# Moving routing, send, exponentials and residual to other steps of a fused attention and expert kernel's rounds

## What was changed

The work stays the same; its places in a round change. Routing, which was interleaved with the first normalization in step 0 of the next round, follows the logits in step 11. The maxima are taken for each head (steps 1 and 2), the differences in step 2, the exponentials in step 3 (was 4), the sums in step 4, and the quotients alone in step 6. The send, which was interleaved with the statistics of the residual in step 5, stands alone in step 4. Output bias goes from step 1 to 3, the residual sum from 4 to 5, its statistics from 5 to 6, the expert input from 7 to 8. The places of the rows move from bank_c to bank_b and a step earlier; GpSimd's second root follows the dispatch.

```diff
-        ps_place = bank_c[:, 0:ROW_TILES * EXPERTS]
-        ps_total = bank_c[:, 128:128 + EXPERTS]
+        ps_place = bank_b[:, 0:ROW_TILES * EXPERTS]
+        ps_total = bank_b[:, 128:128 + EXPERTS]
...
-                if has(i, 2):
-                    root(1, i - 2)
                 if tiles and not (isinstance(m, int) and m == 0):
                     send_back(m - 1, 3)
                 if has(i, 2):
-                    root(2, i - 2)
+                    root(1, i - 2)
                 if has(i, 3) and not last_round(i):
                     dispatch(i - 3, 1 - par)
                 if has(i, 2):
+                    root(2, i - 2)
...
-                after_exp = m < GROUPS_IN_ROUNDS and (n, k) in ((1, 2), (2, 0))
+                after_exp = m < GROUPS_IN_ROUNDS and (n, k) in ((1, 1), (1, 2))
                 if after_exp:
                     hidden_in(K - 2, (k + 1) % 3)
-                early = m < GROUPS_IN_ROUNDS
-                if k == 0 and j >= 2 and not (early and n == 2):
+                if k == 0 and j >= 2:
                     weighted_out(m if n >= 2 else m - 1, (n + 2) % GROUP)
-                if early and (n, k) == (1, 2):
-                    weighted_out(m, 0)
...
-                    if p == (0 if last_round(i) else 4) and has(i, 3):
+                    if p == (0 if last_round(i) else 3) and has(i, 3):
                         act.wait_ge(s_gap, i - 2)
                         act.activation(gap_exp[:, :], gap[:, :], ACT.Exp).then_inc(s_gexp, 1)
-                    if p == 4 and has(i, 1):
+                    if p == 3 and has(i, 1):
                         act.wait_ge(s_sub, i)
                         act.activation(probs[:, :], probs[:, :], ACT.Exp).then_inc(s_exp, 1)
-                    if p == (6 if runs_tiles(m) else 4) and has(i, 0):
+                    if p == (5 if runs_tiles(m) else 4) and has(i, 0):
...
-                    if p == 8 and has(i, 2):
+                    if p == 10 and has(i, 2):
                         act.wait_ge(s_xf, i - 1)
...
-                if p == (0 if last_round(i) else 2) and has(i, 3):
+                if p == (0 if last_round(i) else 1) and has(i, 3):
...
-                        wait(pe, s_s, 2 * i)
+                        wait(pe, s_s, 2 * i - 1)
...
+                    if p == 4 and has(i, 3):
+                        wait(pe, s_placed, i - 2)
                     if p == 5 and has(i, 1):
                         wait(pe, s_s, 2 * i)
-                    if p == 5 and has(i, 3):
-                        wait(pe, s_placed, i - 2)
...
-            def softmax_maxima(i, link):
-                dve.wait_ge(s_s, 2 * i)
-                link(dve.tensor_scalar(probs[:, :], probs[:, :], SCALE_BF16, None, ALU.mult))
-                p4 = probs[:, :].rearrange("p (u n) -> p u n", u=4)
-                link(dve.tensor_reduce(sm_max[:, :], p4, AX.X, ALU.max))
+            def softmax_maxima(i, h, link):
+                dve.wait_ge(s_s, 2 * i - 1 + h)
+                p2 = probs[:, h * 2 * SEQ:(h + 1) * 2 * SEQ]
+                link(dve.tensor_scalar(p2, p2, SCALE_BF16, None, ALU.mult))
+                link(dve.tensor_reduce(sm_max[:, 2 * h:2 * h + 2], p2.rearrange("p (u n) -> p u n", u=2), AX.X, ALU.max))
...
-            def normed_and_route(i, par, link, mark, need):
...
+            def normed(i, link):
...
+            def route(par, mark, need):
...
-            def residual_stats_and_send(i, par, link, mark, need):
...
+            def send_early(i, par, mark, need):
...
-                    if p == 0 and (has(i, 0) or has(i, 3)):
...
-                        normed_and_route(i, other, link0, mark3, need3)
...
-                    if p == 1 and has(i, 2):
-                        output_bias(i, link2)
+                    if p == 0 and has(i, 0):
...
+                        normed(i, link0)
+                    if p == 1 and has(i, 1):
+                        softmax_maxima(i, 0, link5)
                     if p == 2 and has(i, 1):
-                        softmax_maxima(i, link5)
-                    if p == 3 and has(i, 1):
+                        softmax_maxima(i, 1, link5)
                         softmax_differences()
-                    if p == (0 if last_round(i) else 3) and has(i, 3):
+                    if p == (0 if last_round(i) else 2) and has(i, 3):
                         places(i, link4)
-                    if p == 4 and has(i, 2):
-                        residual_sum(i, par, pair, link2, pick)
-                    if p == 5:
-                        residual_stats_and_send(i, other, link2, mark4, need4)
...
-                    if p == 6 and has(i, 1):
-                        softmax_quotients(i, link5, pick)
...
-                    if p == 7 and has(i, 2):
-                        expert_input(i, par, pair, link2, pick)
...
+                    if p == 3 and has(i, 2):
+                        output_bias(i, link2)
+                    if p == 4 and has(i, 3) and not last_round(i):
+                        send_early(i, other, mark4, need4)
+                    if p == 4 and has(i, 1):
+                        softmax_sums(i, link5)
...
+                    if p == 5 and has(i, 2):
+                        residual_sum(i, par, pair, link2, pick)
+                    if p == 6 and has(i, 1):
+                        softmax_quotients(pick)
...
+                    if p == 6 and has(i, 2):
+                        norm_stats(link2, 2, rows(x1))
+                    if p == 7 and has(i, 0):
+                        projection(i, par, 0)
+                    if p == 7:
+                        for k_ in range(8, 13):
+                            pick(k_)
                     if p == 8 and has(i, 1):
...
-                    if p == 8 and has(i, 0):
-                        projection(i, par, 0)
-                    if p == 9 and has(i, 0):
+                    if p == 8 and has(i, 2):
+                        expert_input(i, par, pair, link2)
...
+                    if p == 9 and has(i, -1):
+                        batch_in(i + 1, other, pair + 1 if par == 0 else pair + 2, link1)
+                    if p == 10 and has(i, 0):
                         projection(i, par, 1)
                         values(i, par)
...
-                    if p == 10 and has(i, -1):
-                        batch_in(i + 1, other, pair + 1 if par == 0 else pair + 2, link1)
                     if p == 11 and has(i, 2):
                         logits_in(i, link3)
+                        route(par, mark3, need3)
```

More of the change, by code:

```diff
@@ L1088, in softmax_differences, with softmax_sums @@
                 ins.then_inc(s_sub, 1)
-            def softmax_quotients(i, link, pick):
+            def softmax_sums(i, link):
                 dve.wait_ge(s_exp, i)
@@ L1095, in softmax_quotients @@
                 link(dve.reciprocal(sm_inv[:, :], sm_sum[:, :]))
+            def softmax_quotients(pick):
+                p4 = probs[:, :].rearrange("p (u n) -> p u n", u=4)
                 for u in range(4):
@@ L1098, in softmax_quotients @@
                     if u < 3:
-                        pick(6 + u)
+                        pick(5 + u)
                 ins.then_inc(s_p, 1)
@@ L1147, in residual_sum, with expert_input @@
                 dve.wait_ge(s_x1, i - 1)
-            def expert_input(i, par, pair, link, pick):
+            def expert_input(i, par, pair, link):
                 wait(dve, s_sent[par], 16 * ROW_TILES * TOP_K * (pair - 1))
@@ L1155, in expert_input @@
                 dve.tensor_scalar(o[:, 0, :], x[:, 0, :], ln_mean[:, 2, 0:1], None, ALU.subtract)
-                pick(9)
                 link(dve.tensor_scalar(o[:, 1, :], x[:, 1, :], ln_mean[:, 2, 1:2], None, ALU.subtract))
-                pick(10)
                 dve.tensor_scalar(pay[:, 0, :], o[:, 0, :], ln_inv[:, 2, 0:1], None, ALU.mult)
-                pick(11)
                 dve.tensor_scalar(pay[:, TOP_K, :], o[:, 1, :], ln_inv[:, 2, 1:2], None, ALU.mult).then_inc(s_xf, 1)
-                pick(12)
             def logits_in(i, link):
@@ L1166, in logits_in @@
                 link(dve.tensor_copy(logits[:, :, :], ps_logits.rearrange("p (t e) -> p t e", t=ROW_TILES)))
-            def normed_and_route(i, par, link, mark, need):
-                norm_due, route_due = has(i, 0), has(i, 3)
+            def normed(i, link):
                 x, xc = rows(x_in), rows(xn)
[L1172 to L1210, removed]
@@ new lines, in normed @@
+                dve.wait_ge(s_root[0], i + 1)
+                dve.reciprocal(ln_inv[:, 0, :], ln_std[:, 0, :]).then_inc(c_inv, 1)
+                dve.tensor_scalar(xc[:, 0, :], x[:, 0, :], ln_mean[:, 0, 0:1], None, ALU.subtract)
+                link(dve.tensor_scalar(xc[:, 1, :], x[:, 1, :], ln_mean[:, 0, 1:2], None, ALU.subtract))
+                dve.wait_ge(c_inv, i + 1)
+                dve.tensor_scalar(xc[:, 0, :], xc[:, 0, :], ln_inv[:, 0, 0:1], None, ALU.mult)
```

(104 more changed lines are left out.)

## The program it belongs to

```python
x = L0_attn_base                                   # (16, 256, 256), bf16
x = x + layernorm(attention(layernorm(x)))         # 2 heads of 128, relu on q, k, v and y
x = x + layernorm(experts(layernorm(x)))

def attention(x):
    q, k, v = relu(x @ Wq.T + bq), relu(x @ Wk.T + bk), relu(x @ Wv.T + bv)   # then split into heads
    attn = softmax((q @ k.T) / sqrt(128))
    return relu((attn @ v) @ Wo.T + bo)

def experts(x):                                    # 8 experts, the 2 best of each token, inner size 688
    logits = x @ router_w.T
    top_v, top_i = top_k(logits, 2)
    combine = sum(one_hot(top_i, 8) * softmax(top_v)[..., None], axis=1)
    y = down(silu(x @ gate.T) * (x @ up.T))        # for each expert, in float32
    return sum(combine * y)
```

## Baseline

| what | before |
|---|---|
| time, median of 3 runs | 689.91 us |
| profiled execution: its own time | 686.39 us |
| profiled execution: span | 684.3 us |
| TensorE (PE) busy | 566.8 us, 83% |
| VectorE (DVE) busy | 422.3 us, 62% |
| ScalarE (ACT) busy | 401.9 us, 59% |
| GpSimd (POOL) busy | 271.4 us, 40% |
| mean share of the DMA queues q1 and q0 | 44.9% and 18.8% |

### Its profile

One profiled execution on the slowest core, in us unless ns is written; L12 is line 12 of the kernel. 1 busy time (PEld: TensorE's weight loads), 2 busy tenths in 40 slices (PEclk: granted clock), 3 DMA queues, 4 the chain that ended last, 5 costly groups with the idle time before them and its releaser, 6 DMA issues. The chain is left out here.

```text
span 684.3 us, 14574 instructions
## 1 busy us (share of the span) xinstructions
PE 566.8 (83%) x3454; PEld 435.6 (64%) x3454; DVE 422.3 (62%) x1992; ACT 401.9 (59%) x1123; POOL 271.4 (40%) x334
## 2 busy tenths in 40 slices
PE   4666573999999999999899999989898999999800
PEld 2333341677777777878677787767676778888600
DVE  3889898767777767767777777666341222222156
ACT  5877664667575757667575657566353444444336
POOL 3012244054544544353545535353474322332244
PEclk9987976799999999999999999999999999999955
DMA  4543764465657666766666666666566688767588
GB/s 151 173 145 114 209 226 140 121 151 147 155 152 154 157 152 148 166 148 152 148 150 159 157 156 144 150 159 162 137 158 140 168 223 219 158 164 157 114 273 226
DMA packets 78718, 110.82 MB, mean 162 GB/s; under 512 B 9632, under 2 KB 43552, under 8 KB 78640
## 3 DMA queue, kind: packets, MB, share of 16 engines
q1 hardware_dynamic: 61152, 89.43, 44.9%
q0 software_dynamic: 17488, 20.47, 18.8%
HBM read 82.98 MB, written 26.88 MB: 161 GB/s over the span
## 5 line engine op out<-in xcount | busy, mean ns | idle before, releaser
L834 PE MATMUL bank<-arena 128*128 128x256 f32 (+1 forms) x852 | 223.3, 385 | 0.9 <-ACT arena L653 0.9
L813 PE MATMUL bank<-gu_wide,xT_buf 128*128 x568 | 177.4, 434 | 1.1 <-ACT xT_buf L648 0.6
L1339 DVE TENSOR_TENSOR arena<-arena,bank 128x256 f32<-128x256 f32 (+1 forms) x213 | 82.4, 388 | 153.8 <-ACT arena L642 152.8
L642 ACT ACTIVATE arena<-bank 128x256 f32<-128x256 f32 (+1 forms) x213 | 78.1, 367 | 157.9 <-PE bank L813 157.7
L834 PEld LDWEIGHTS bank<-arena 128*128 128x128 f32 (+1 forms) x852 | 145.7, 191 | 13.2 <-ACT arena L653 1.2
L559 POOL DMA_INDIRECT expert_sum<-y_buf,meta x71 | 112.6, 1586 | 17.7 <-issue 9.1
L813 PEld LDWEIGHTS bank<-gu_wide,xT_buf 128*128 128x128 f32 x568 | 104.0, 193 | 18.3 <-issue 1.5
L500 POOL TENSOR_TENSOR ln_std<-ln_var,half 128x2 bf16<-128x2 bf16 x48 | 40.8, 849 | 170.7 <-DVE ln_var L1063 84.1
L653 ACT ACTIVATE arena<-bank 128x128 f32<-128x128 f32 (+1 forms) x426 | 94.0, 276 | 4.6 <-PE bank L822 4.6
L536 POOL TENSOR_TENSOR pace<-half 128x1 bf16<-128x1 bf16 x87 | 18.8, 216 | 183.1 <-ACT y_buf L663 133.4
L822 PE MATMUL bank<-identf,arena 128*128 128x128 f32 (+1 forms) x426 | 81.7, 273 | 3.0 <-DVE arena L1339 3.0
(11 more groups left out here) (195 smaller groups left out, 894.7 us busy)
## 6 DMA issues: line engine op xcount, KB each, us to landing
arena<-in_down_dram SPq DMA_DIRECT2D x213, 256.0 KB, 2.9
arena<-in_gate_up_dram SPq DMA_DIRECT2D x16, 512.0 KB, 4.0
tile_rows<-dispatched SPq DMA_DIRECT2D x71, 65.0 KB
work<-in_base_dram SPq DMA_DIRECT2D x32, 128.0 KB, 2.7
out_dram<-work POOLq DMA_DIRECT2D x16, 256.0 KB, 2.6
expert_sum<-y_buf SPq DMA_DIRECT2D x16, 256.0 KB, 3.8
gu_narrow<-expert_sum SPq DMA_DIRECT2D x8, 512.0 KB, 7.2
arena<-in_gate_up_dram SPq DMA_DIRECT2D x16, 176.0 KB, 3.4
```

Of the source, the lines that this page charges most:

```text
L642: act.activation(gated[k], ps_gu[k][:, 0:w], ACT.Silu).then_inc(s_gated, 1)
L813: last = pe.matmul(ps_gu[k][:, 0:w], x[:, n % 2, q // parts], weights.rearrange("p a n -> p (a n)"), start=(q == 0), stop=(q == CHUNKS * p ...
L834: last = pe.matmul(ps_out, hT[0:size, K % 2, q, :], down_w[0:size, K % DOWN_SLOTS, q * DIM:(q + 1) * DIM], start=(k == 0 and q == 0), stop ...
L1339: dve.tensor_tensor(gated[k], gated[k], ps_gu[k][:, w:2 * w], ALU.mult).then_inc(s_h, 1)
```

## On the chip

Faster: a run takes 2.4% less time than it did.

The changed kernel takes 673.17 us (median of 4 runs, 669.81 to 674.86) against 689.78 us for the kernel before (4 runs): a ratio of 0.976, 95% interval 0.973 to 0.979.

The account below looks back on a forecast made before the run. TensorE bounds from about 120 us, idling mostly for the quotients; VectorE bounds before. About 9 us gained in tile rounds, 3 lost early, 2 gained by the send: 8 us less, 682 us, between 676 and 690.5.

Parts of the forecast that it names:

- The quotients: VectorE's last softmax quotients in step 6: end near 233.7 us against 235.3, before TensorE reaches the transposes at 234.1; wait goes.
- The expert input's new wait: Expert input behind the probabilities' copy in step 8: ends near 239.05 us, TensorE wants it at 238.6, about 0.45 us wait.
- The sum for a round: Rounds with tiles: 0.8 us gained in each of eleven rounds, about 9 us in all.
- the slower side: Early rounds cost 6 us; later expert input and exponentials before next tile's rows cancel the gain: about 695 us, chance 0.15.
- The rounds before the tiles: Rounds 3 to 5: routing and send lose interleaving, some 1.2 us more VectorE each, about 3 us lost.
- an earlier send: First tile's rows: the earlier send should shorten TensorE's 3.7 us wait by about 2 us.
- The range: Whole kernel: 682 us predicted, between 676 and 690.5 us; faster 0.74, same 0.11, slower 0.15.

## Looking back

### Why the prediction was right in direction and too small

**The main cause of the measured gain** is that the exponentials, and with them the softmax sums, come a step earlier, so that the softmax quotients are ready when TensorE transposes them: in a round with tiles this takes away 1.4 us. With the exponentials, the sums and the send that hangs on them put back, the changed kernel took 696.2 us instead of 672.9 us. But the gain is only had where the rows of the next group's first tile come in time as well. The kernel before takes 688 to 690 us. With the exponentials and sums alone moved, the sums in front of the send, it took 708.4 us; with the send a step earlier, in front of the sums, 680.5 us; with VectorE's selection of the next tiles put ahead of the expert input too, 670.9 us. These three parts give the whole gain.

In the changed kernel's rounds with tiles the send need not even be early: with every send 3 us later, so that its transfers began 14.4 us after a round's start as in the kernel before, the mean round grew by only 0.05 to 0.2 us (that kernel took 690.1 us, mostly for time lost outside these rounds). What made the kernel before 20 us slower was the send pushed back by the sums, from 14.4 to 16.6 us after a round's start. The exponentials and the selection moved in the kernel before, with the send kept at its old time, were not tried.

**The quotients: right.** The forecast put their end at 233.7 us and TensorE's arrival at 234.1 us; in the trace they ended at 233.5 us and the transposes began at 233.7 us with no wait.

```profile
233.25 0.27 DVE L1096 TENSOR_SCALAR work<-work,sm_inv 128x256 bf16<-128x256 bf16 x1
```

**The expert input's new wait: right in kind and in size.** The forecast had it end at 239.05 us, with 0.45 us of wait for TensorE; it ended at 238.8 us, and from 150 to 460 us 10 waits came to 4.3 us.

```profile
238.53 0.28 DVE L1157 TENSOR_SCALAR payload<-work,ln_inv 128x256 bf16<-128x256 bf16 x1
```

```profile
PE bank L780 <- DVE payload L1157: 4.3, 10, 0.5
```

**The sum for a round: too small; this is the step that failed.** The forecast took 1.26 us less 0.45 us, so 0.8 us a round and 9 us in all. Measured were 1.25 us a round, 2.5 us in the first, and 14.5 us over rounds 6 to 16. Taking the starts of the same matmuls in round 8 of either trace, each from its round's start, gives where the time went:

| place in the round | us |
|---|---|
| in front of the quotients' transposes | -1.40 |
| around the row transposes of step 7, which had waited for the late product of step 5 | -0.43 |
| around the row transposes of step 10 | -0.37 |
| elsewhere | -0.03 |
| for the next tile's rows, which ScalarE now copies behind the exponentials | +0.32 |
| for the expert input | +0.68 |
| sum | -1.23 |

The forecast's sum left out the two row transposes; it left out the copy as well, which it named only on the slower side. It also took the printed idle time, 1.26 us, for the whole cost of the wait.

**What the forecast did not see** is the second chain, the loads of the next group's rows. It treated the send as a matter of the first tile only. In the kernel before, in the round that begins at 247.56 us, the loads began 22.3 us after the round's start, and TensorE came to the rows at 25.4 us, where it had waited 0.17 us:

```profile
269.89 1.42 SPq L386 DMA_DIRECT2D tile_rows<-dispatched  x2
272.98 0.27 PE L793 MATMUL bank<-ident,tile_rows 128*128 128x128 bf16 x2 [0.17 <-issue]
```

The rows came just when TensorE reached them, so most of 1.4 us taken away in front of them turns into a wait for rows. The kernel with the exponentials and the send moved shows it: its loads began where they did in the kernel before, and TensorE waited 1 us a round for the rows. With the send pushed back by the sums, and the loads with it, the wait was 2.2 us a round. In the changed kernel the selection ends at 20.6 us and the loads begin at 21.6 us, soon enough. So the removal of the quotients' wait, which was the forecast's whole reason, was not sufficient, and that the forecast came out on the right side owes something to luck: the change also moved the selection, and kept the send in front of the sums.

**The rounds before the tiles: the loss and the gain were both misjudged a little.** The forecast had 3 us lost in rounds 3 to 5, where routing and send lose their interleaving, and 2 us gained by an earlier send. In the two traces of the changed kernel rounds 2 to 4 took 3.8 and 3.7 us more than before and round 5 1.2 and 1.1 us less, 2.7 and 2.6 us lost together. Round 6 began 5.0 and 3.3 us later; the rest of that stands before round 2, where the traces of all kernels scatter from 32.3 to 35.5 us. TensorE's 3.7 us wait for the first tile's rows in round 5 fell to 0.3 us or less, but a wait of 3.1 us for the expert input took most of its place. The routing does not look like the main cause of the loss: the two kernels that moved the send and left the routing interleaved lost 3.5 and 2.8 us in rounds 2 to 4, and the one that moved the exponentials alone 0.6 us. These are single traces, so it stays open what the send's move costs there.

**The range.** By trace the forecast was -9 + 1 = -8 us against -14.5 + 5.0 - 1.9 = -11.4 us. The other 5.2 us of the 16.6 belong to no stage: the traced execution of the kernel before was 3.4 us faster than its median, that of the changed kernel 1.5 us slower, and 0.3 us lies between times and spans. A second trace of the changed kernel has a span shorter by 2.2 us. The 1.9 us after round 17's start were not traced to a cause.

**The exponentials' table loads.** Each round pays one load of ScalarE's tables of 1.28 us on either side of the exponentials, before and after the change, and this makes them long: in the changed kernel 2.56 of the 4.34 us from 224.66 to 229.00 us are loads. The Trainium skill's page "ScalarE: Activation LUTs", section "What ACT_TABLE_LOAD costs", gives about 1283 ns for the load and about 1380 ns of drain beside it. The trace agrees with the first and shows no such drain: the operation before the load ended at 224.65 us, the load began at 224.66 us, and the first exponential followed at 225.96 us.

### What to carry to other kernels

A wait that ends last hides the chains that end just behind it. Before pricing its removal, list for the same round what every later instruction of the bound engine waits for, and when that would come: here the next group's rows stood right behind, with 0.2 us of wait already. When work of an engine that runs its instructions in the order written is moved earlier, look at what is pushed back behind it. Put what releases a long transfer, here the send and the selection of the tiles, in front of elementwise work whose reader comes later.

### What the runs showed of the hardware that was not expected

In the kernel before with the exponentials and sums alone moved a step earlier (708.4 us), TensorE's granted clock fell after one of its waits for rows. Busy time by stretch of that kernel (us; matmuls, weight loads, VectorE, ScalarE, GpSimd, then the granted clock as a share of full speed, the DMA share and GB/s):

```profile
215.00:219.00 4.00, 0.78 (x4) 0.35 (x2) 0.00 (x0) 0.77 (x2) 1.49 (x1) 1.00 0.76 124
219.00:221.00 2.00, 1.80 (x6) 1.48 (x7) 1.38 (x8) 0.38 (x1) 1.47 (x2) 0.58 0.54 160
221.00:223.00 2.00, 2.00 (x18) 1.58 (x17) 0.51 (x2) 0.82 (x3) 1.05 (x2) 0.57 0.86 185
223.00:226.00 3.00, 3.00 (x19) 2.36 (x18) 1.18 (x11) 1.14 (x4) 0.00 (x0) 1.00 0.35 96
```

After 3.4 us without a matmul the clock was 0.57 to 0.58 of full speed over the next 4 us, so for most of them at the lower level of 1.2 GHz, and the first four gate and up matmuls took 2.07 us, where they take 1.17 us in the changed kernel's round. So this wait cost more than its length: from its end to the next round the same matmuls took 7.24 us (219.19 to 226.43 us) against 5.68 us in the changed kernel (240.41 to 246.09 us), 1.56 us more on top of 3.42 us of idle time.
